# Graph layer on one core: a second tile of every block takes its node features by column copies, and sums are kept in PSUM

**Profile.** How to read it: one execution, slowest core, us unless ns; L and a number is a source line. 1 busy time by engine, 2 the same in 40 slices (tenths; PEclk the granted TensorE clock), 3 DMA queues, 4 the chain that set the end, 5 groups by cost and what they waited for, 6 DMA issues and landing times.

```text
span 2005.0 us, 45381 instructions
## 1 busy us (share of the span) xinstructions
PE 1594.3 (80%) x9490; PEld 1549.3 (77%) x9490; DVE 1396.6 (70%) x9280; ACT 946.0 (47%) x6845; POOL 1501.9 (75%) x1575
## 2 busy tenths in 40 slices
PE   6989767777879777878878779878777887788776
PEld 5879767777878777878878779777777877788776
DVE  4467777767767667767767767667667667767674
ACT  1235555445455454454445444545545544545541
POOL 7777777777777777777777777777777777777773
PEclk8965677766555666555556655556666556556565
DMA  9744344434434334344344344343343343343341
GB/s 295 237 140 124 107 127 126 124 106 127 125 106 127 120 109 126 108 123 126 105 126 124 105 128 122 106 127 123 106 128 122 107 127 109 122 127 115 114 123 42
DMA packets 127598, 250.11 MB, mean 125 GB/s; under 512 B 46056, under 2 KB 85282, under 8 KB 113890
## 3 DMA queue, kind: packets, MB, share of 16 engines
q1 hardware_dynamic: 75337, 141.59, 21.3%
q0 software_dynamic: 50048, 102.60, 19.0%
q10 hardware_dynamic: 1921, 3.43, 0.6%
HBM read 234.43 MB, written 13.06 MB: 123 GB/s over the span
## 4 chain that ended last, share of the span: by engine, by line
POOL 72%; issue 23%; PE 2%; DVE 1%; DMA 1%; ACT 0%; POOLq 0%; SPq 0%; DVEq 0%
POOL rows L520 72%; PE banks L598 1%; DMA acc<-xT 1%; DVE acc L772 0%; DMA y_rows<-acc 0%; PE banks L624 0%; PE banks L622 0%; DMA rows<-y_rows,src_idx 0%; PE banks L609 0%; DVE most L788 0%; DVE least L786 0%; PE banks L653 0%; PE banks L630 0%; ACT rows L419 0%; DVE stats L909 0%
## 5 line engine op out<-in xcount | busy, mean ns | idle before, releaser
L520 POOL DMA_INDIRECT rows<-y_rows,src_idx x1468 | 1406.6, 958 | 447.7 <-issue 447.7
L630 PEld LDWEIGHTS banks<-onehot,msg 128*128 128x128 f32 x3328 | 667.4, 297 | 416.4 <-issue 273.7
L630 PE MATMUL banks<-onehot,msg 128*128 128x48 f32 x3328 | 684.0, 372 | 374.4 <-ACT msg L447 367.6
L622 PE MATMUL banks<-wm,edge_buf 128*128 128x128 f32 x3328 | 756.0, 397 | 0.0
L436 ACT ACTIVATE acc<-acc 128x4 uint8 x6208 | 633.4, 190 | 218.6 <-issue 215.6
L622 PEld LDWEIGHTS banks<-wm,edge_buf 128*128 128x128 f32 x3328 | 659.9, 293 | 0.0
L1000 DVE COPY acc<-acc 128x4 uint8 x6208 | 505.3, 197 | 183.6 <-issue 183.4
L447 ACT ACTIVATE msg<-msg 128x512 f32<-128x512 f32 x416 | 258.9, 622 | 278.0 <-DVE msg L1035 243.4
L1035 DVE TENSOR_TENSOR msg<-banks,rows 128x512 f32<-128x512 f32 x404 | 277.3, 686 | 149.8 <-DMA rows<-y_rows,src_idx 126.6
L424 ACT ACTIVATE stdev<-moments,eps 120x1 f32<-120x1 f32 (+1 forms) x206 | 60.7, 294 | 511.3 <-DVE moments L914 508.1
L859 DVE TENSOR_TENSOR onehot<-iota_f,dst_rel 128x192 f32<-128x192 f32 x416 | 146.4, 352 | 109.9 <-issue 106.1
(11 more groups left out here) (90 smaller groups left out, 721.4 us busy)
## 6 DMA issues: line engine op xcount, KB each, us to landing
edge_buf<-edgesT SPq DMA_DIRECT2D x104, 1024.0 KB
rows<-y_rows,src_idx POOLq DMA_INDIRECT x1468
acc<-xT SPq DMA_DIRECT2D x25, 256.0 KB, 6.5
y_rows<-acc SPq DMA_DIRECT2D x25, 256.0 KB, 5.2
xT_buf<-xT SPq DMA_DIRECT2D x102, 60.0 KB
x_buf<-x_rows SPq DMA_DIRECT2D x102, 60.0 KB
out<-out_buf SPq DMA_DIRECT2D x102, 60.0 KB
acc<-columns_of_blocks SPq DMA_DIRECT2D x97, 0.5 KB
```

The source lines that it names most:

```text
L520: pool.indirect_dma_start(into[:, j * F:(j + 1) * F], None, table, bass.IndirectOffsetOnAxis(ap=indices[:, tile:tile + 1].bitcast(U32), ax ...
L622: last = pe.matmul(z, edges[:, tile * P:(tile + 1) * P], wm[:, 1, :], start=True, stop=x_cols is None)
L630: pe.matmul(bank_sum, msg[:, s, j * F:(j + 1) * F], hot[:, j, :], start=(first and j == 0), stop=(final and j == GROUP - 1), skip_group_ch ...
```

**Old kernel.**

- median of three runs: 2005.28 us
- the profiled execution's own time, and its span: 2006.81 us, 2005.0 us
- GpSimd (POOL) busy: 1501.9 us, 75%
- TensorE (PE) busy: 1594.3 us, 80%
- VectorE (DVE) busy: 1396.6 us, 70%
- ScalarE (ACT) busy: 946.0 us, 47%
- chain that ended last: GpSimd 72%, issue 23%, all else 5%
- mean granted TensorE clock: 0.612

**Task.**

```python
msg_in = jnp.concatenate([x[src], edge_attr], axis=-1)
msg = jax.nn.relu(msg_in @ W_msg + b_msg)
summed = jax.ops.segment_sum(msg, dst, num_segments=n)
counts = jax.ops.segment_sum(jnp.ones((msg.shape[0],), x.dtype), dst, num_segments=n)
mean_msg = summed / jnp.maximum(counts, 1.0)[:, None]
h = jnp.concatenate([x, mean_msg], axis=-1) @ W_upd + b_upd
mu = jnp.mean(h, axis=-1, keepdims=True)
var = jnp.mean(jnp.square(h - mu), axis=-1, keepdims=True)
h = (h - mu) * jax.lax.rsqrt(var + LN_EPS) * gamma + beta
h = jax.nn.relu(h + x)
return _layernorm(x + h, axis=-1)
```

**Patch.** In every block from the seventh on, two tiles in place of one take their features by column copies, 256 columns a block: 112 by VectorE in chunks of 16 and 12, and 144 by ScalarE in chunks of 20 and 16, two chunks to a group. GpSimd makes 14 gathers a block. The register loads for a chunk are written behind the copies or the add or relu ahead of it. TensorE adds the window sums into four PSUM banks, at an address held in a register, two groups behind the products; ScalarE copies a finished segment to SBUF, and the additions into the ring on VectorE are gone. One one-hot instruction makes a block's 16 tiles. The steps of a node tile's update are spread over three blocks.

```diff
-COLUMN_TILE = TILES - 1
-DVE_COLUMNS = 64
-ACT_COLUMNS = P - DVE_COLUMNS
+BANK = 512
+COLUMN_TILES = (2, 2)
+MOST_TILES = max(COLUMN_TILES)
+FIRST_COLUMN_TILE = TILES - MOST_TILES
+COLUMNS = MOST_TILES * P
+DVE_CHUNKS = (((16, 12),) * 4,) * 2
+ACT_CHUNKS = (((20, 16),) * 4,) * 2
...
 QUAD = 4
+SUM_LAG = 2
...
+        def chunks_of(chunks, s):
+
+            following = chunks[s + 1][:1] if s + 1 < GROUPS else ()
...
+            def load_columns(slot, at, many):
+                return register_values(mybir.EngineType.Activation, column_at[0:1, slot, at:at + many],
+                                       COLUMN_BASE, COLUMN_BASE + 4 * (n_nodes - 1))
+
+            def copy_columns(slot, at, values):
                 for e, value in enumerate(values):
-                    to = turned_at[slot] + at + e + COLS
+                    to = COLS + slot * COLUMNS + at + e
                     ins = act.activation(x_bytes[:, 4 * to:4 * to + 4], x_bytes[:, bass.ds(value - COLUMN_BASE, 4)],
                                          ACT.Copy)
-                ins.then_inc(act_columns, 1)
-
-            def relu(i, half, updates=True, ahead=False):
+                ins.then_inc(act_columns[slot], 1)
+
+            def copy_segment(i, half, bank):
+
+                n = block_of(i, half) - LAG
+                act.wait_ge(sums_ready, GROUPS * (n + 1) + GROUPS)
+                if not (isinstance(n, int) and n == 0):
+                    act.wait_ge(roll_done, n)
+                act.activation(seg_sums[:, half, :, :].rearrange("p a n -> p (a n)"), banks[:, bank, 0:2 * SEG], ACT.Copy)\
+                   .then_inc(seg_copied, 1)
+
+            def relu(i, half, updates=True, roots=True, ahead=False, listed=False, bank=None):
                 b = block_of(i, half)
+                slot = 1 - half
+                at = ACT_FIRST[slot]
                 if ahead:
-                    act.wait_ge(columns_in[1 - half], 16 * (i + half - LISTED // 2 + 1))
+                    values = load_columns(slot, at, ACT_CHUNKS[slot][0][0])
                 for s in range(GROUPS):
-
-                    act.wait_ge(added[GROUPS * half + s], i + 1)
-                    act.activation(msg[:, s, :], msg[:, s, :], ACT.Relu).then_inc(relu_done, 1)
-                    if s >= 2 and updates:
-                        square_root(b - LAG, s - 2)
-                    if ahead:
-                        columns(i, half, s)
+                    chunks, following = chunks_of(ACT_CHUNKS[slot], s)
+                    for k in range(len(chunks) if ahead else 1):
+                        if ahead:
+                            copy_columns(slot, at, values)
+                            at += chunks[k]
+                        if k == 0:
+
+                            if s == GROUPS - 1 and listed:
+                                act.wait_ge(columns_in[half], 16 * (i + 2 - LISTED // 2))
+                            act.wait_ge(added[GROUPS * half + s], i + 1)
+                            act.activation(msg[:, s, :], msg[:, s, :], ACT.Relu).then_inc(relu_done, 1)
+                        if ahead and k < len(following):
+                            values = load_columns(slot, at, following[k])
+                    if s == 2 and updates:
+                        copy_segment(i, half, bank)
+                    if s in (1, 3) and roots:
+                        square_root(b - LAG - 1, s // 2)
...
-                        tiles = min(tiles, GROUP - 1)
+                        tiles = min(tiles, GROUP - COLUMN_TILES[b % 2])
...
-                    if turned is not None and tile == COLUMN_TILE:
-                        x_cols = turned
+                    if turned is not None and tile >= TILES - column_tiles:
+                        x_cols = turned[:, (tile - FIRST_COLUMN_TILE) * P:(tile - FIRST_COLUMN_TILE + 1) * P]
...
-            def sum_group(group, s, first=False):
-
-                bank = s % 2
+            def load_places(first, groups):
+
+                return register_values(mybir.EngineType.PE, places[0:1, bass.ds(SUM_LAG + first, groups)],
+                                       0, (SEGMENTS - 1) * BANK + NT - 1)
+
+            def sum_group(group, s, half, place):
+
                 pe.wait_ge(relu_done, group + 1)
-                pe.wait_ge(onehot_ready, group + 1)
-                if not first:
-
-                    pe.wait_ge(acc_done, group - 1)
-                window_sums(sums[:, bank, 0:WINDOW], sums[:, bank, WINDOW:2 * WINDOW], s, onehot[:, s, :, :])\
-                    .then_inc(sums_ready, 1)
+                for j in range(GROUP):
+                    pe.matmul(seg_places[:, bass.ds(place, WINDOW)], msg[:, s, j * F:(j + 1) * F],
+                              onehot[:, half, GROUP * s + j, :], start=False, stop=(j == GROUP - 1), skip_group_check=True)
+                for j in range(GROUP):
+
+                    last = pe.matmul(seg_places[0:COUNTED, bass.ds(place + SEG, WINDOW)], ones[:, 0:COUNTED],
+                                     onehot[:, half, GROUP * s + j, :].bitcast(BF16)[:, 1::2],
+                                     start=False, stop=(j == GROUP - 1), skip_group_check=True)
+                last.then_inc(sums_ready, 1)
...
-                    sum_group(group - 1, (s - 1) % GROUPS)
-                    if s == 2 and updates:
+                                  turned=turned_x[:, half, :] if turned else None, column_tiles=COLUMN_TILES[half]).then_inc(z_ready, 1)
+                    if s == SUM_LAG:
+                        pe.wait_ge(onehot_ready, b + 1)
+
+                        pe.wait_ge(seg_zeroed, SEGMENTS if zeroed is not None else b + SEGMENTS - 2)
+                    sum_group(group - SUM_LAG, (s - SUM_LAG) % GROUPS, half if s >= SUM_LAG else 1 - half, block_places[s])
+                    if s == GROUPS - 1 and updates:
                         if early:
                             pe.wait_ge(consts_in, 16 * 4)
-                        update_tile(b - LAG, half, seg, 32 * i)
-
-            run_block(0, 1, early=True, updates=False)
-            run_block(1, 0, early=True, seg=segment(0))
-            run_block(1, 1, seg=segment(1))
+                        update_tile(b - LAG, half, bank, 32 * i)
...
+            def make_onehot(i, half, first=False):
                 b = block_of(i, half)
                 if not first:
 
-                    dve.wait_ge(sums_ready, GROUPS * (b - 1) + s + 1)
-                dve.tensor_tensor(onehot[:, s, :, :],
-                                  iota_f[:, 0:WINDOW].unsqueeze(1).to_broadcast([P, GROUP, WINDOW]),
-                                  dst_rel[:, b, s, :].unsqueeze(2).to_broadcast([P, GROUP, WINDOW]),
-                                  ALU.is_equal).then_inc(onehot_ready, 1)
-
-            def accumulate(group, s, base, first=False):
-
-                dve.wait_ge(sums_ready, group + 1)
-                if first:
-                    dve.wait_ge(acc_zeroed, 1)
-                else:
-
-                    dve.wait_ge(acc_done, group)
-                dve.tensor_tensor(ring[:, :, bass.ds(base, WINDOW)], ring[:, :, bass.ds(base, WINDOW)],
-                                  sums[:, s % 2, 0:2 * WINDOW].rearrange("p (a w) -> p a w", a=2),
-                                  ALU.add).then_inc(acc_done, 1)
-
-            def bases_of(first, groups):
-
-                return register_values(mybir.EngineType.DVE, places[0:1, bass.ds(1 + first, groups)],
-                                       0, SEGMENTS * SEG - WINDOW)
-
+                    dve.wait_ge(sums_ready, GROUPS * (b - 1))
+                dve.tensor_tensor(onehot[:, half, :, :],
+                                  iota_f[:, 0:WINDOW].unsqueeze(1).to_broadcast([P, TILES, WINDOW]),
+                                  dst_rel[:, b, :, :].rearrange("p g j -> p (g j)").unsqueeze(2)
+                                  .to_broadcast([P, TILES, WINDOW]), ALU.is_equal).then_inc(onehot_ready, 1)
+
+            def zero_segments(first, past):
+                for k in range(first, past):
+                    dve.memset(segs[:, k, 0:2 * SEG], 0.0).then_inc(seg_zeroed, 1)
...
+                    roll().then_inc(roll_done, 1)
...
+                    if zeroed is not None:
+                        zero_segments(zeroed, zeroed + 1)
...
+            def load_columns(slot, at, many):
+                return register_values(mybir.EngineType.DVE, column_at[0:1, slot, at:at + many],
+                                       COLUMN_BASE, COLUMN_BASE + 4 * (n_nodes - 1))
+
+            def copy_columns(slot, at, values):
                 for e, value in enumerate(values):
-                    to = turned_at[slot] + at + e + COLS
+                    to = COLS + slot * COLUMNS + at + e
                     ins = dve.tensor_copy(x_bytes[:, 4 * to:4 * to + 4], x_bytes[:, bass.ds(value - COLUMN_BASE, 4)])
...
-                ins.then_inc(dve_columns, 1)
-
```

(179 more changed lines are left out.)

206 lines of the change are left out of this document (85 added, 121 removed).

**Predicted.** GpSimd bounds the kernel at 18.9 us a block; the change moves the limit to ScalarE, with VectorE close, at 20.9. 97 x 2.0 is 195 us more, about 2200 us, range 1950 to 2340.

**Effect.** The edit cost 13.8% of the run time.

The changed kernel takes 2282.2 us, the median of four runs (2276.48 to 2283.93), against 2004.9 us before, also the median of four: a ratio of 1.1384 (95% interval 1.1369 to 1.1399), 277 us slower. The profiled execution took 2276.48 us.

What follows compares the result with a forecast made beforehand.

Steps and rivals of the forecast that it cites:

- GpSimd was the limit and would cease to be: GpSimd's gathers: 15 make a block of 18.9 us; one fewer would make 17.6 us, while the limit moves to ScalarE.
- a GpSimd limit: If GpSimd still set the pace at 17.6 us a block: a gain of about 122 us, time 1885 us.
- ScalarE's copies would set the pace at 20.9 us, out of 21.7 to 22.7: ScalarE's block: 144 copies 14.7 us, address loads 3.5 to 4.5, relus 2.5, roots and segment copy about 1; 20.9 after hiding.
- Address loads of 3.5 to 4.5 us a block: On ScalarE, ahead of its eight chunks of copies a block: 3.5 to 4.5 us where nothing hides them.
- early loading: On ScalarE, loading the next addresses early hides a part, so 20.9 us was taken from 21.7 to 22.7.
- VectorE had been named as close: VectorE near ScalarE's 20.9 us: 112 copies 9.1 us, address loads 3.8 us, beside adds, one-hots and update.
- The address loads that it was charged with, 3.8 us a block: On VectorE, eight chunks a block at 0.47 us of address loading each: 3.8 us.
- TensorE has room and its sums lose their wait for the relu: TensorE gets one product more a block and has room; its sums come later but no longer wait for the relu.
- The rival, loads that hide fully and 1885 us: ScalarE's address loads hide behind queued copies, it needs under 17.6 us, GpSimd stays the limit: 1885 us; chance of faster 0.23.

**Why the prediction held in its time and failed in its mechanism.**

The forecast was 2200 us; 2282.2 were measured. The main cause: the copies of the second column tile with the loads of their addresses, and two waits that the change put across VectorE's path, add up in one chain to 21.2 us a block, above the 17.5 us that 14 gathers need. Half of the copies, with shorter loads and the waits kept, brought the kernel from 2282 to 1885.22 us; both waits moved out of the way, with all copies kept, to 1992.98 us. Either is enough to take the loss away; neither the copies nor the waits make it alone.

**GpSimd was the limit and would cease to be: right.** It was foreseen at 18.9 us a block before and 17.6 with one gather fewer. In the changed kernel it stood idle for VectorE's adds for 431.2 us; with half of the copies left out it set the pace again at 400 us / 319 gathers x 14 = 17.55 us, and the time fell to 1885.22 us, the figure that the prediction gave for a GpSimd limit.

**ScalarE's copies would set the pace at 20.9 us, out of 21.7 to 22.7: wrong, this is the step that failed.** Address loads of 3.5 to 4.5 us a block were taken from the 0.44 to 0.56 us of idle that each chunk of copies had shown before, and early loading was expected to hide only 0.8 to 1.8 us of them. That idle belonged to a ScalarE that had just waited: it is held at a wait for VectorE, passes a relu of 622 ns, and only then gets to its loads. With both waits out and all 144 copies in, a block of ScalarE lasted 17.8 us with its loads, from a square root to the same one of the next block; copies followed the relu at once, and gaps of some 0.8 us in all were left. What a full ScalarE needs was overstated by 3 us, and it was not the limit: VectorE held 74% of that kernel's last chain. VectorE had been named as close. The address loads that it was charged with, 3.8 us a block, left it idle for some 2.1 us in the changed kernel.

**That the time still came near is luck: two errors offset each other.** In place of the 3 us that ScalarE did not need stood two waits that were not foreseen, though both stand in the code of the change. First, SyncE issues in order, and the next list of column addresses stood behind node loads that wait for the third part of the update: VectorE's fourth add waited 1.2 us a block for it. Putting the list ahead gave 2132.49 us. Second, TensorE's products for the update wait for VectorE's addition at the end of a block, and the next block's first products stand behind them: VectorE's first add waited 1.1 us a block, and moving the update behind those products gave 2134.74 us. Some 150 and 147 us, and 289 together: independent, and more than the waits' own 116 and 110 us. Part of the rest shows in the profiles: VectorE's idle time ahead of its copies fell as well, from 93.4 us to 69.7 and 67.6, as the copies behind an add that no longer waits follow it at once. What then remains was not separated.

The Trainium skill, page "DMA: Bandwidth & Descriptors", section "Latency and other measured facts", puts a floor of about 800 ns under any transfer to or from DRAM, however small. The trace is in keeping with it: the list of 1 KB took 1.6 us from its issue to the add that waited for it, and in the kernel with one column tile, where the list has 0.5 KB, it took 1.7 us (1019.22 to 1020.91). Half the length did not bring the list sooner; the earlier issue did.

**TensorE has room and its sums lose their wait for the relu: half right.** Its time in work was no limit, and the idle time ahead of the sums fell from 374.4 us to 42.6. But a wait came elsewhere: 357.4 us in 1500 for the addition at the block's end. After 8.6 us without a product the granted clock was 0.50, the lower level of 1.2 GHz, and the next block's first eight products took 2.06 us where eight of the same form took 1.16 us in a stretch at 1.00. That is 0.9 us on the path that VectorE then waits on. The long wait is not shown to be the reason: with the update moved behind the next block's first products, the granted clock was 0.50 from 1000 to 1020 us too, although TensorE stood still for only 1.1 us there.

**The rival, loads that hide fully and 1885 us: its condition nearly came true once the waits were gone, its time did not.** With both waits moved away the loads hid on ScalarE but for some 0.8 us a block; its block of 17.8 us, at VectorE's pace, was just above the 17.6 us that the rival asked for, and the kernel took 1992.98 us. VectorE's block of some 17.4 us, from one-hots to one-hots, is then as long as GpSimd's, so nothing absorbs the stop at the end of a turn of the loop, 4.6 us in the mean of 20. GpSimd stood still for VectorE's adds for 97.9 us in that kernel, most of the 108 us that part it from 1885. The stop was there before, ahead of the one-hots, once in four blocks (3.42 us here, 3.57 a turn later):

```profile
820.57 0.36 DVE L859 TENSOR_TENSOR onehot<-iota_f,dst_rel 128x192 f32<-128x192 f32 x1 [3.42 <-issue]
```

GpSimd, with the buffers of two blocks ahead of it, gathered on through it. That it is the stop which keeps the kernel from 1885 us is read from the trace and was not tried by a longer loop body.

The Trainium skill, page "Runtime: NRT & Kernel Launch", section "Instruction fetch mechanics", says that a taken branch to a place outside the instruction buffer's window waits until those instructions are fetched. The trace of the changed kernel shows the stop, 3.7 us in the mean (66.7 us, 18 times); that it is a fetch, no run here shows.

**The rest of the change is nearly free.** With one column tile and all else of it the kernel took 2007.21 us, a ratio of 1.0041.

**What to carry to other kernels.**

When work moves from a bounding engine to others, sum the other engines' own path with its address loads and with every wait that the change puts across it, not the busy time of each: here two waits of 1.1 to 1.2 us, each on an instruction that another engine or queue had placed behind something unrelated, decided between a time some 0.5% under the old one and a loss of 14%. Look in each in-order queue for what stands ahead of the transfer or product that the fullest engine needs next. Idle time ahead of an instruction, taken from an engine that waits for others, is no price for a full engine: it can hide once the engine no longer waits.

**What the runs showed of the hardware.**

A register load from SBUF depends on where it starts, not only on its length. In the run that began its chunks at words that are no multiple of four, eight words took 608 ns from word 28 and 1852 ns from word 42; six took 823 ns from word 36 and 1416 from word 22. Each of these four times returned within 30 ns in all 97 blocks. With all starts and lengths multiples of four, loads of 4 and 8 words took 338 to 853 ns on VectorE. Half as many copies gave 2302.4 us in uneven chunks and 1885.22 us in even ones. Beside the layout of the list, these two kernels differ only in 8 copies a block that go to ScalarE in place of VectorE, an estimated 0.6 us a block at 77 ns each, or 60 us of the 417: here the layout decided whether halving the copies gained anything.
